# GpSimd subtracts the maximum, ScalarE takes the exp of a batch in two instructions

## The chip, the cores and the metric

The kernel runs on one core of a Trainium2 chip. The metric is the device time of one execution in microseconds; the median of several is compared.

## The reference

A block of a network: a conditioned input projection, a gated linear recurrence ("mixer"), a windowed attention against a paged key/value cache, and a quantised feed-forward part with a gelu. The change lies in the softmax of the attention:

```python
qg = q.reshape(Bx, G, GSZ, Tx, HD)
scores = jnp.einsum('bghtd,bgsd->bghts', qg, k_all) * SCALE
allowed = (kpos <= pos) & (kpos > pos - WINDOW)
scores = jnp.where(allowed, scores, -jnp.inf)
p = jax.nn.softmax(scores, axis=-1)
o = jnp.einsum('bghts,bgsd->bghtd', p, v_all)
```

There are 8 batches of 128 positions, 8 query heads in 4 groups of 32 columns, and a window of 128 keys, so that 256 key columns are enough for each query.

## The kernel before

The program is written engine by engine: each engine has its own list of instructions, and semaphores order them. Up to about 380 us the mixer, its output projection and the normalised queries, keys and values are computed. The last part is a loop over the eight batches in which the stages of several batches overlap: while the attention of batch n is computed, the feed-forward input of batch n - 1 and its output for batches n - 2 and n - 3 run beside it.

For batch n the way of the scores is this. TensorE computes them for all 8 heads (`scores`, 128 x 256 for each head, in PSUM). VectorE takes one head after the other in `masked(n)`: one instruction adds the mask, writes the head's 256 columns into `nwt[:, n % 2]` in SBUF and gives the row maximum `mx`. Then one small instruction makes `nb`, the maximum times -1/16. ScalarE's `exps(n)` runs eight exps of 256 columns in place, each with its head's `nb` as bias. TensorE's `probabilities(n, ...)` turns the 16 blocks of 128 columns in four quarters (each waits for two heads), ScalarE copies each quarter out of PSUM (`probabilities_out`), and `weighted(n)` multiplies with the values.

The order of each engine's list is fixed by hand. In VectorE's loop at step n: `hidden_quantised(n-2)`, `attention_quantised(n-1)`, `turned_out(n-2)`, `input_out(n-1)`, `finished(n-3)`, `masked(n+1)`, `weights_out(n)`. `input_out(n-1)` waits for TensorE's `ffn_input(n-1)`, which stands in TensorE's list behind the third quarter of `probabilities(n)`. In ScalarE's loop: the four evictions of `probabilities_out(n)`, a table load for the gelu, `keys_out(n+2)`, the gelu of batch n - 1, a table load for the exp, `exps(n+1)`.

GpSimd's list in this part holds `written(n)`, two indirect gathers of new keys and values for batch n, eight times, and after some of them `query_products`, which finish the rotation of the last four batches' queries. TensorE's `keys(n)` waits for the gathers of batch n.

Of the kernel before, what the change touches and what calls it, by code (L numbers as in the profile page):

```python
# [21 lines left out]
ALU = mybir.AluOpType  # L22
ACT = mybir.ActivationFunctionType
# [3 lines left out]
B, T, DM = 8, 128, 256  # L27
# [4 lines left out]
DI = H * HP  # L32
# [8 lines left out]
AH, AG, HD = 8, 4, 32  # L41
# [7 lines left out]
NKEY = 2 * WIN  # L49
# [9 lines left out]
SM_SCALE = 1.0 / 16.0  # L59
# [36 lines left out]
def build(nc, d, out):  # L96
    ctx = ExitStack()
    with ctx:
        def sb(name, shape, dt=F32, where=ctx):
            return where.enter_context(nc.sbuf_tensor(name, shape, dt))  # L100

        def sem(name):
            return ctx.enter_context(nc.semaphore(name))

        def sems(names):
            return [sem("s_" + name) for name in names.split()]
# [99 lines left out]

        s_qt, s_qte, s_mask = sems("qt qte mask")

        s_kt, s_kte, s_sc, s_max, s_nb, s_exp = sems("kt kte sc max nb exp")

        s_pt, s_pte, s_sum, s_pv, s_o = sems("pt pte sum pv o")

# [59 lines left out]
        nwt = sb("nwt", [P, 2, DI])  # L272
# [26 lines left out]
        mx = sb("mx", [P, 2, AH])  # L299
        nb = sb("nb", [P, 2, AH])  # L300
# [129 lines left out]
        def _(pool):  # L430
# [154 lines left out]
            for n in range(B):  # L585
                s = n % 2
# [21 lines left out]
            def query_products(m):  # L608

                pool.wait_ge(s_qqn, m - QL + 1)  # L610
                pool.wait_ge(s_qr, 2 * m - 2)
                for t, dst in enumerate((tsin, tcos)):
                    nc.gpsimd.tensor_tensor(
                        dst[:, m % 2, 0:QW].rearrange("p (h e) -> p h e", e=HD),
                        qn[:, m % 2, 0:QW].rearrange("p (h e) -> p h e", e=HD),
                        rot[:, t, m, 0, :, :].rearrange("p u i -> p (u i)").unsqueeze(1).broadcast_to([P, AH, HD]),
                        ALU.mult).then_inc(s_qrot, 1)

            def written(b):

                for hf, dst in enumerate((kv_old, kv_new)):
                    nc.gpsimd.indirect_dma_start(dst[:, b, :], None, new_d,
                                                 bass.IndirectOffsetOnAxis(ap=wini[:, hf, b:b + 1], axis=0),
                                                 bounds_check=TOK - 1, oob_is_err=False).then_inc(s_kv[b], 16)
# [3 lines left out]
            pool.wait_ge(s_newd[0], 16 * B // 2)  # L628
            pool.wait_ge(s_newd[1], 16 * B // 2)
            pool.wait_ge(s_old, 16 * B)  # L630
            for n in range(B):
                written(n)
                if n == 1:
                    query_products(QL)
                    query_products(QL + 1)
                if n in (2, 3):
                    query_products(QL + n)

        @block.scalar
        def _(act):  # L640
# [139 lines left out]
            for n in range(B):  # L780
# [17 lines left out]
                if n in (4, 5):  # L798
# [4 lines left out]
                                         scale=wrms[:, n - 4:n - 3]).then_inc(s_wq, 1)  # L803
# [16 lines left out]
            def exps(n):  # L820

                s = n % 2
                act.wait_ge(s_nb, n + 2 if n else 1)
                for h in range(AH):
                    if n == 0 and h == AH // 2:
                        act.wait_ge(s_nb, 2)
                    sl = slice(h * NKEY, (h + 1) * NKEY)
                    nc.scalar.activation(nwt[:, s, sl], nwt[:, s, sl], ACT.Exp, bias=nb[:, s, h:h + 1],  # L828
                                         scale=SM_SCALE).then_inc(s_exp, 1)
# [22 lines left out]
            keys_out(0)  # L852
            keys_out(1)
            exps(0)
            for n in range(B + 1):
                if n < B:
                    probabilities_out(n, 0, 4)
                    if n:
                        nc.scalar.activation(std[:, 0:1], ones[:, 0:1], ACT.Gelu)
                else:  # L860
                    act.wait_ge(s_xt, B)
                    act.wait_ge(s_h, B - 2)
                    nc.scalar.activation(xqT[:, (B - 1) % 2, :, :].rearrange("p k n -> p (k n)"), bank[:, 7, 0:P].bitcast(F16),
                                         ACT.Identity, bias=magic[:, 2:3]).then_inc(s_xte, 1)
                if n + 2 < B:
                    keys_out(n + 2)
                if n:
                    m = n - 1
                    if m >= 2:
                        act.wait_ge(s_gq, m - 1)  # L870
                    if m < B - 1:
                        act.wait_ge(s_h, m + 1)
                        nc.scalar.activation(hid[:, m % 2, :], bank[:, 5:7, :].rearrange("p a n -> p (a n)"),
                                             ACT.Gelu, scale=back[:, 0, m:m + 1]).then_inc(s_gelu, 1)
                    else:
                        for c in range(2):
                            act.wait_ge(s_h, m + 1 + c)
                            nc.scalar.activation(hid[:, m % 2, c * 512:(c + 1) * 512], bank[:, 5 + c, :],
                                                 ACT.Gelu, scale=back[:, 0, m:m + 1]).then_inc(s_gelu, 1)
                if n + 1 < B:  # L880
                    exps(n + 1)
# [8 lines left out]
        def _(dve):  # L890
# [403 lines left out]
            def masked(n):  # L1294

                s = n % 2
                if n >= 2:
                    dve.wait_ge(s_pt, 4 * n - 4)
                    dve.wait_ge(s_nb, n)
                for h in range(AH):  # L1300
                    dve.wait_ge(s_sc, 4 * n + h // 2 + 1)
                    nc.vector.tensor_tensor_reduce(
                        out=nwt[:, s, h * NKEY:(h + 1) * NKEY], in0=bank[:, 1 + h // 2, (h % 2) * NKEY:(h % 2 + 1) * NKEY],
                        in1=maskb[:, n, :], scale=1.0, scalar=NEG, op0=ALU.add, op1=ALU.max,
                        accum_out=mx[:, s, h:h + 1]).then_inc(s_max, 1)
                    if n == 0 and h == AH // 2 - 1:
                        dve.wait_ge(s_max, AH // 2)
                        nc.vector.tensor_scalar(nb[:, 0, 0:AH // 2], mx[:, 0, 0:AH // 2], -SM_SCALE, None, ALU.mult).then_inc(s_nb, 1)
                dve.wait_ge(s_max, 8 * n + 8)
                if n >= 2:  # L1310
                    dve.wait_ge(s_exp, 8 * n - 8)
                h0 = 0 if n else AH // 2
                nc.vector.tensor_scalar(nb[:, s, h0:AH], mx[:, s, h0:AH], -SM_SCALE, None, ALU.mult).then_inc(s_nb, 1)

# [16 lines left out]
            for n in range(B):  # L1331
                nc.vector.tensor_scalar(maskb[:, n, :], jm, thr[:, n:n + 1], NEG, ALU.is_lt, ALU.mult).then_inc(s_mask, 1)
            dve.wait_ge(s_mask, B)
            masked(0)
            rotate_queries(QL)
            query_scaled(QL + 2)
# [96 lines left out]
            for n in range(B):  # L1433
                if n >= 2:
                    hidden_quantised(n - 2)
                if n:
                    attention_quantised(n - 1)
                if n >= 2:
                    turned_out(n - 2)
                if n:  # L1440
                    input_out(n - 1)
                if n >= 3:
                    finished(n - 3)
                if n + 1 < B:
                    masked(n + 1)
                if n == 0:
                    rotate_queries(QL + 1)
                if n == 1:
                    rotate_queries(QL + 2)
                    rotate_queries(QL + 3)  # L1450
                weights_out(n)
# [499 lines left out]
```

## Time and profile before

| | us |
|---|---|
| median of three executions | 476.25 (475.9 to 476.81) |
| profiled execution, in all | 474.31 |
| its span | 472.5 |
| PE busy | 445.5 (94%) |
| VectorE (DVE) busy | 346.5 (73%) |
| ScalarE (ACT) busy | 240.9 (51%) |
| GpSimd (POOL) busy | 137.2 (29%) |

The shares are means over parts with different limits. The attention loop, from about 380 us on, is a fifth of the span; what counts for the change is which engine ends last there. The granted clock of TensorE is full throughout.

### The profile page before, as it was taken

How to read it: one execution, taken by the hardware profiler on the slowest of the kernel's cores; microseconds unless marked ns; L12 is line 12 of the kernel's file. 1: busy time of each engine (PE TensorE's matmuls, PEld its weight loads, DVE VectorE, ACT ScalarE, POOL GpSimd, SP SyncE). 2: the span in 40 equal slices, each digit the busy share in tenths (PEclk: the TensorE clock that was granted, in tenths of full speed). 3: DMA queues.
4: the chain of work that ended last, by engine and by line, in shares of the span. 5: the costliest groups of instructions: out<-in, count | busy, mean ns of one | idle time of the engine just before them, and what ended most of it. 6: DMA issues, size and time to landing. Idle time of an engine off the chain costs nothing.

```text
span 472.5 us, 9606 instructions
## 1 busy us (share of the span) xinstructions
PE 445.5 (94%) x3490; PEld 362.0 (77%) x3490; DVE 346.5 (73%) x722; ACT 240.9 (51%) x450; POOL 137.2 (29%) x150
## 2 busy tenths in 40 slices
PE   6999999999999999999999999989999888888874
PEld 2579889889889889889789788878888555565552
DVE  1498794995976877967958947964564867899966
ACT  1363554454444534634535534324236468999972
POOL 1774522412502403303303100627431387000000
PEclk9999999999999999999999999999999999999999
DMA  6646334323423521432333100621100111000000
GB/s 230 250 122 219 110 104 89 85 93 89 105 83 78 133 77 57 133 89 79 104 97 75 44 1 1 252 108 34 57 22 13 47 35 51 8 12 23 15 12 33
DMA packets 27050, 38.63 MB, mean 82 GB/s; under 512 B 3013, under 2 KB 22985, under 8 KB 26640
## 3 DMA queue, kind: packets, MB, share of 16 engines
q1 hardware_dynamic: 25616, 35.98, 25.5%
q0 software_dynamic: 1408, 2.33, 1.9%
q8 instruction: 14, 0.23, 0.2%
q14 instruction: 12, 0.10, 0.1%
HBM read 36.96 MB, written 2.23 MB: 83 GB/s over the span
## 4 chain that ended last, share of the span: by engine, by line
PE 79%; ACT 11%; DVE 5%; issue 3%; DMA 1%; POOL 0%; SPq 0%; DVEq 0%; ACTq 0%
PE bank L1608 9%; PE bank L1527 7%; PE bank L1507 7%; PE bank L1575 7%; PE bank L1509 6%; PE bank L1510 6%; PE bank L1542 5%; ACT nwt L828 3%; PE bank L1556 3%; PE bank L1555 3%; PE bank L1554 3%; PE bank L1543 3%; PE bank L1544 3%; PE bank L1566 3%; PE bank L1765 2%
## 5 line engine op out<-in xcount | busy, mean ns | idle before, releaser
L987 DVE TENSOR_TENSOR_SCAN dec<-dec,con 128x1024 f32<-128x1024 f32 x32 | 76.2, 2380 | 1.2 <-DMA dec<-dec_scratch 1.2
L659 ACT COPY bcT<-bank 128x512 f32<-128x512 f32 x64 | 37.6, 588 | 48.8 <-PE bank L1510 48.7
L1608 PE MATMUL bank<-woutT,y_T 128*128 128x257 f32 x256 | 58.0, 380 | 0.0
L696 ACT ACTIVATE sz<-bank 128x512 f32<-128x512 f32 x32 | 19.1, 598 | 73.8 <-PE bank L1544 70.4
L1013 DVE TENSOR_TENSOR gT<-bank,dec 128x512 f32<-128x512 f32 x64 | 40.8, 680 | 21.0 <-PE bank L1527 20.6
L1608 PEld LDWEIGHTS bank<-woutT,y_T 128*128 128x128 f32 x256 | 47.8, 190 | 6.4
L1507 PE MATMUL bank<-h0hi,wbc_hi 128*128 128x512 f32 x128 | 52.5, 410 | 0.0
L1509 PE MATMUL bank<-h0lo,wbc_hi 128*128 128x512 f32 x128 | 50.1, 392 | 0.0
L1510 PE MATMUL bank<-h0hi,wbc_lo 128*128 128x512 f32 x128 | 49.9, 390 | 0.0
L1025 DVE TENSOR_TENSOR ysum<-bank,xd 128x512 f32<-128x512 f32 x32 | 22.1, 690 | 32.2 <-PE bank L1575 22.1
L551 POOL TENSOR_SCALAR woutT<-woutT,gam 128x256 f32<-128x256 f32 x16 | 14.8, 925 | 103.8 <-PE bank L1575 103.8
L1542 PE MATMUL bank<-h0hi,wxz_hi 128*128 128x256 f32 x128 | 39.4, 308 | 0.0
L1527 PE MATMUL bank<-bcT 64*128 64x128 f32 x512 | 37.2, 285 | 0.0
L1554 PE MATMUL bank<-wxz_hi,h0hi 128*128 128x256 f32 x128 | 36.2, 283 | 0.0
L1555 PE MATMUL bank<-wxz_lo,h0hi 128*128 128x256 f32 x128 | 36.2, 283 | 0.0
L1556 PE MATMUL bank<-wxz_hi,h0lo 128*128 128x256 f32 x128 | 36.2, 283 | 0.0
L1527 PEld LDWEIGHTS bank<-bcT 64*128 64x128 f32 x512 | 31.1, 187 | 6.6 <-issue 5.6
L1544 PE MATMUL bank<-h0hi,wxz_lo 128*128 128x256 f32 x128 | 36.1, 282 | 0.0
L1543 PE MATMUL bank<-h0lo,wxz_hi 128*128 128x256 f32 x128 | 36.1, 282 | 0.0
L1575 PE MATMUL bank<-gT,x_sb 128*64 128x128 f32 x512 | 35.0, 279 | 0.1
L1575 PEld LDWEIGHTS bank<-gT,x_sb 128*64 128x64 f32 x512 | 27.3, 136 | 5.5 <-issue 5.2
L1507 PEld LDWEIGHTS bank<-h0hi,wbc_hi 128*128 128x128 f32 x128 | 24.0, 187 | 9.6 <-ACT bcT L659 2.8
(268 smaller groups left out, 1005.7 us busy)
## 6 DMA issues: line engine op xcount, KB each, us to landing
dec<-dec_scratch SPq DMA_DIRECT2D x32, 512.0 KB, 5.1
wbc<-in_wbc SPq DMA_DIRECT2D x8, 512.0 KB, 6.2
wxz<-in_wxz SPq DMA_DIRECT2D x8, 512.0 KB, 3.5
woutT<-in_woutT SPq DMA_DIRECT2D x1, 2080.0 KB, 11.8
nwt<-in_w SPq DMA_DIRECT2D x2, 1024.0 KB, 8.7
x<-in_x SPq DMA_DIRECT2D x2, 512.0 KB, 4.8
newkv_scratch<-kvrow SPq DMA_DIRECT2D x8, 128.0 KB, 1.7
out_x<-y_T SPq DMA_DIRECT2D x8, 128.0 KB, 1.7
```

Source lines behind the costliest of these rows:

```text
L987: nc.vector.tensor_tensor_scan(of, of, eye, 0.0, ALU.mult, ALU.add).then_inc(s_scan, 1)
L1507: nc.tensor.matmul(bank[:, u % 2, :], wbc_hi[:, k, ms], h0hi[:, k, sl], start=k == 0, stop=False)
L1509: nc.tensor.matmul(bank[:, u % 2, :], wbc_hi[:, k, ms], h0lo[:, k, sl], start=False, stop=False)
L1510: last = nc.tensor.matmul(bank[:, u % 2, :], wbc_lo[:, k, ms], h0hi[:, k, sl], start=False, stop=k == KD - 1)
L1527: last = nc.tensor.matmul(bank[:, 2 + 2 * s + e, b * PT + i * T:b * PT + (i + 1) * T], bcT[rows, i, ts], bcT[rows, 2 + i, ts], start=True, ...
L1542: nc.tensor.matmul(to, wxz_hi[:, k, zs], h0hi[:, k, pair], start=k == 0, stop=False)
L1543: nc.tensor.matmul(to, wxz_hi[:, k, zs], h0lo[:, k, pair], start=False, stop=False)
L1554: nc.tensor.matmul(to, h0hi[:, k, ts], wxz_hi[:, k, 0:GW], start=k == 0, stop=False)
L1555: nc.tensor.matmul(to, h0hi[:, k, ts], wxz_lo[:, k, 0:GW], start=False, stop=False)
L1556: last = nc.tensor.matmul(to, h0lo[:, k, ts], wxz_hi[:, k, 0:GW], start=False, stop=k == KD - 1)
L1575: last = nc.tensor.matmul(bank[e * HP:(e + 1) * HP, 6, i * PT + b * T:i * PT + (b + 1) * T], x_sb[:, s, b * GW + h * HP:b * GW + (h + 1) * ...
L1608: last = nc.tensor.matmul(bank[:, 4 + n % 2, 0:DM + 1], y_T[:, c, n * T:(n + 1) * T], woutT[:, c, 0:DM + 1], start=c == 0, stop=c == FT - 1)
```

## The change

For batches 2 to 7 GpSimd subtracts each head's maximum from its 256 masked scores, in place and head by head (`lowered`). ScalarE then runs two exps of 1024 columns each with the scale alone, the first after four heads, the second after eight. VectorE no longer makes `nb` for these batches. Batches 0 and 1 stay as they were. In GpSimd's list `lowered(2)` stands behind `written(4)`, `lowered(3)` behind `written(5)`, and so on; `lowered(6)` and `lowered(7)` end the list.

```diff
--- before.py
+++ after.py
@@ -206,7 +206,7 @@
 
         s_qt, s_qte, s_mask = sems("qt qte mask")
 
-        s_kt, s_kte, s_sc, s_max, s_nb, s_exp = sems("kt kte sc max nb exp")
+        s_kt, s_kte, s_sc, s_max, s_nb, s_sub, s_exp = sems("kt kte sc max nb sub exp")
 
         s_pt, s_pte, s_sum, s_pv, s_o = sems("pt pte sum pv o")
 
@@ -628,13 +628,24 @@
             pool.wait_ge(s_newd[0], 16 * B // 2)
             pool.wait_ge(s_newd[1], 16 * B // 2)
             pool.wait_ge(s_old, 16 * B)
+            def lowered(n):
+
+                for h in range(AH):
+                    of = nwt[:, n % 2, h * NKEY:(h + 1) * NKEY]
+                    pool.wait_ge(s_max, 8 * n + h + 1)
+                    nc.gpsimd.tensor_scalar(of, of, mx[:, n % 2, h:h + 1], None, ALU.subtract).then_inc(s_sub, 1)
+
             for n in range(B):
                 written(n)
+                if n >= 4:
+                    lowered(n - 2)
                 if n == 1:
                     query_products(QL)
                     query_products(QL + 1)
                 if n in (2, 3):
                     query_products(QL + n)
+            lowered(B - 2)
+            lowered(B - 1)
 
         @block.scalar
         def _(act):
@@ -820,6 +831,12 @@
             def exps(n):
 
                 s = n % 2
+                if n >= 2:
+                    for c in range(2):
+                        sl = slice(c * DI // 2, (c + 1) * DI // 2)
+                        act.wait_ge(s_sub, 8 * (n - 2) + 4 * c + 4)
+                        nc.scalar.activation(nwt[:, s, sl], nwt[:, s, sl], ACT.Exp, scale=SM_SCALE).then_inc(s_exp, AH // 2)
+                    return
                 act.wait_ge(s_nb, n + 2 if n else 1)
                 for h in range(AH):
                     if n == 0 and h == AH // 2:
@@ -1296,7 +1313,10 @@
                 s = n % 2
                 if n >= 2:
                     dve.wait_ge(s_pt, 4 * n - 4)
-                    dve.wait_ge(s_nb, n)
+                    if n < 4:
+                        dve.wait_ge(s_nb, n)
+                    else:
+                        dve.wait_ge(s_sub, 8 * (n - 4) + 8)
                 for h in range(AH):
                     dve.wait_ge(s_sc, 4 * n + h // 2 + 1)
                     nc.vector.tensor_tensor_reduce(
@@ -1306,9 +1326,9 @@
                     if n == 0 and h == AH // 2 - 1:
                         dve.wait_ge(s_max, AH // 2)
                         nc.vector.tensor_scalar(nb[:, 0, 0:AH // 2], mx[:, 0, 0:AH // 2], -SM_SCALE, None, ALU.mult).then_inc(s_nb, 1)
+                if n >= 2:
+                    return
                 dve.wait_ge(s_max, 8 * n + 8)
-                if n >= 2:
-                    dve.wait_ge(s_exp, 8 * n - 8)
                 h0 = 0 if n else AH // 2
                 nc.vector.tensor_scalar(nb[:, s, h0:AH], mx[:, s, h0:AH], -SM_SCALE, None, ALU.mult).then_inc(s_nb, 1)
```

## Rows read from the trace of the kernel before

**Rows 1.** The page: the span, and GpSimd's busy tenths in 40 slices.
```profile
span 472.5 us, 9606 instructions
...
POOL 1774522412502403303303100627431387000000
```

**Rows 2.** By stretch: us, busy us (instructions) of PE, PEld, DVE, ACT, POOL; clock; DMA.
```profile
400.00:420.00 20.00, 16.95 (x184) 11.61 (x180) 17.96 (x68) 19.23 (x35) 0.60 (x1) 1.00 0.05 16
```

**Rows 3.** The chain that ended last, one batch: start us, us, what.
```profile
410.78 2.54 ACT nwt L828 x7
...
414.28 0.63 PE bank L1765 x4
```

**Rows 4.** Timeline of the attention loop: start us, us, engine, line, operation [idle before].
```profile
395.19 0.41 DVE L1302 CUSTOM_DVE_ANT_0 nwt<-bank,y_T 128x256 f32<-128x256 f32 x1
...
400.33 3.30 ACT L828 ACTIVATE nwt<-nwt,nb 128x256 f32<-128x256 f32 x8
...
405.23 0.41 DVE L1302 CUSTOM_DVE_ANT_0 nwt<-bank,y_T 128x256 f32<-128x256 f32 x1
...
410.37 3.30 ACT L828 ACTIVATE nwt<-nwt,nb 128x256 f32<-128x256 f32 x8
...
415.06 0.29 DVE L1422 TENSOR_SCALAR y_T<-bank 128x256 bf16<-128x256 f16 x1
...
415.27 0.48 DVE L1430 SCALAR_TENSOR_TENSOR y_T<-bank,back,x 128x256 f32<-128x256 f32 x1
...
415.66 0.41 DVE L1302 CUSTOM_DVE_ANT_0 nwt<-bank,y_T 128x256 f32<-128x256 f32 x1
...
417.98 1.12 ACT L873 ACTIVATE y_T<-bank,back 128x1024 f32<-128x1024 f32 x1
...
418.53 0.17 DVE L1313 TENSOR_SCALAR nb<-mx 128x8 f32<-128x8 f32 x1
...
419.11 1.28 ACT L828 ACT_TABLE_LOAD   x1
419.19 0.45 DVE L1344 STREAM_TRANSPOSE y_T<-bank 128x256 f32<-128x256 f32 x1 [0.49 <-PE bank L1827]
...
420.41 3.30 ACT L828 ACTIVATE nwt<-nwt,nb 128x256 f32<-128x256 f32 x8
...
445.78 0.41 DVE L1302 CUSTOM_DVE_ANT_0 nwt<-bank,y_T 128x256 f32<-128x256 f32 x1
...
450.04 3.30 ACT L828 ACTIVATE nwt<-nwt,nb 128x256 f32<-128x256 f32 x8
```

**Rows 5.** Groups by line and form: busy us, mean ns | idle before.
```profile
L873 ACT ACTIVATE y_T<-bank,back 128x1024 f32<-128x1024 f32 x7 | 7.8, 1115 | 1.5 <-PE bank L1784 1.5
...
L613 POOL TENSOR_TENSOR rbuf<-rbuf,rot 128x256 f32<-128x256 f32 x8 | 5.6, 726 | 0.3 <-DVE rbuf L1198 0.2
...
L665 ACT CAST wbc_hi<-wbc 128x1024 fp32r<-128x1024 f32 x7 | 7.3, 1047 | 0.0
```

**Rows 6.** GpSimd: all of line 551 (ns min/median/max), and two rows of its timeline.
```profile
L551 POOL TENSOR_SCALAR woutT<-woutT,gam x16: 922/925/932, 127.3 to 260.4; 128x256 f32<-128x256 f32 x16
...
379.33 2.77 POOL L613 TENSOR_TENSOR rbuf<-rbuf,rot 128x256 f32<-128x256 f32 x4
...
395.61 1.00 POOL L622 DMA_INDIRECT kv_old<-newkv_scratch,wini  x1 [0.30 <-issue]
```

**Rows 7.** Timeline: GpSimd and VectorE side by side at four places.
```profile
127.20 0.69 DVE L1025 TENSOR_TENSOR ysum<-bank,xd 128x512 f32<-128x512 f32 x1 [0.40 <-PE bank L1575]
...
352.41 1.22 DVE L1266 TENSOR_SCALAR nwt<-nwt 128x2048 f32<-128x2048 f32 x1
352.57 1.78 POOL L602 TENSOR_TENSOR rbuf<-rbuf,rot 128x128 f32<-128x128 f32 x2 [5.88 <-DVE rbuf L1169]
...
368.24 0.88 POOL L602 TENSOR_TENSOR rbuf<-rbuf,rot 128x128 f32<-128x128 f32 x2 [5.22 <-DVE rbuf L1169]
...
422.42 0.75 DVE L1327 TENSOR_SCALAR y_T<-y_T,qscale 128x1024 f32<-128x1024 f32 x1
```

## The prediction

> **What bounds the kernel now.** I read the page first, then the table by stretch of time, then the chain that ended last, and last the timeline of one batch of the attention stage. The page shows GpSimd with nothing in the last six slices, the last 71 us or so [rows 1]. Only the attention stage is touched, from about 395 us on. In the table by stretches ScalarE is busy for 19.23 of 20 us there, VectorE for 17.96, GpSimd for 0.60 [rows 2]: one engine full, one nearly full, one free. The chain confirms it: it runs through ScalarE (the exps hold it longest), leaves it for TensorE's transposes of the probabilities and comes back [rows 3]. So what ends last in a batch is the exps of ScalarE, and the transposes, the ffn input and VectorE's next masking follow on them.
>
> The timeline gives the loop in numbers [rows 4]. I call M the start of a batch's first masking on VectorE and E the end of its last exp. Batch 4 has M = 415.66 and E = 420.41 + 3.30 = 423.71. From E of one batch to M of the next there is always the same work: an eviction by ScalarE, four transposes, two transposes of the ffn input, VectorE's input_out (415.06) and finished (415.27). From E = 413.67 of batch 3 to M = 415.66 of batch 4 that is 1.99 us; for batch 3 it is 1.60 (403.63 to 405.23), since `finished` begins one batch later. None of it is changed. From M to E of the six batches that the change touches, the rows give [rows 4] 8.44 (batch 2: 395.19 to 403.63), 8.44 (batch 3: 405.23 to 413.67), 8.05 (batch 4, and the same 8.06 in batches 5 and 6, which repeat it 10.04 us apart, as 410.37 and 420.41), and 7.56 in batch 7 (445.78 to 453.34, no key eviction before it). Together 48.6 us.
>
> **What the change removes.** Eight exps of 256 columns take 3.30 us. Two of 1024 without a bias have no row; ScalarE's 1024-column passes have: 1.047 for a cast from SBUF, 1.115 for a gelu out of PSUM with a pointer scale [rows 5]. I take 1.05. So 2.1 in place of 3.30, 1.2 us a batch. VectorE loses one `nb` instruction of 0.17 a batch; I cost that at nothing, since right behind it VectorE waits 0.5 us for TensorE's sums, the idle time on its transpose [rows 4]. If that wait were gone it would give 0.2 us a batch.
>
> **What it adds, and where.** GpSimd now stands between the masking and the exp, with eight subtractions in line. The nearest row is its own TENSOR_SCALAR of 128x256 with a pointer scalar, in place: 922 to 932 ns over sixteen of them [rows 6]. Spacing: four independent GpSimd operations of 726 ns [rows 5] took 2.77 us together [rows 6], a step of 0.68, 0.05 less than one lasts; where one waits for another the gap is a few hundredths, and I bound the step by 1.0. So eight subtractions take from 7 x 0.87 + 0.93 = 7.0 us to 8 x 1.0 = 8.0; I take 7 x 0.90 + 0.93 = 7.2. VectorE masks the eight heads in 2.87 us (415.66 to 418.53), 0.36 each, so GpSimd is never short of work after the first head: its 7.2 us are in series.
>
> They also share something with VectorE. Two GpSimd products of 128x128 took 0.88 us alone and 1.78 where VectorE's 1.22 us TENSOR_SCALAR in SBUF (L1266) began just before them [rows 7]; so GpSimd stood for 0.90. In the window of the subtractions VectorE runs one such operation a batch, the quantising of 1024 columns, 0.75 us, at M + 6.8 (422.42 less 415.66) [rows 7]. Scaled it costs GpSimd 0.90 x 0.75 / 1.22 = 0.55; at the most, as it may fall beside a tail. I take 0.4, from 0 to 0.6. The masking itself (PSUM and one SBUF input) I cost at nothing: VectorE's L1025 is of that kind and ran with its 0.69 at 127.20 [rows 7], beside the first of the sixteen (127.3), and none of those was stretched.
> The Trainium skill names this rule (GPSIMD Engine Reference, Key points): the SBUF interfaces are shared, and the conflict is with VectorE instructions in a two-port mode or with two SBUF inputs. By that rule the allowance of 0.4 stays; without it the sum would be 2.4 us lower.
>
> New M to E: the first mask 0.42 with the read of its maximum, handover 0.08, subtractions 7.2, the allowance 0.4, handover 0.05, the second exp of 1024 columns 1.05: 9.2 us. Bounds: 0.5 + 7.0 + 0 + 0.05 + 1.05 = 8.6 and 0.5 + 8.0 + 0.6 + 0.05 + 1.1 = 10.25.
> Nothing else ends later in that span. The first exp needs four subtractions (M + 4.1). ScalarE is free from its gelu at M + 3.44 (419.10) anyhow. Even if its 1.28 us table load comes only after the wait, the first exp ends at M + 6.4, well ahead of the last subtraction at M + 8.1. So the gain of 1.2 on ScalarE turns into idle time.
>
> **Moved in GpSimd's queue.** The four gathers of `written(5)` and `written(6)`, and the two of `written(7)`, are now issued between the subtractions of neighbouring batches. Two gathers take 1.0 us each with 0.30 between [rows 6], 2.6 with what lies around them. After the last subtraction of a batch, the next maximum comes 1.1 (exp) + 1.60 or 1.99 + 0.5 = 3.2 or 3.6 us later. Slack 0.6 and 1.0, so I cost them at nothing; without the slack each would cost up to 2.6, three times. `keys` wants their data a batch later, some 8 us. `masked(n)` waits for the subtractions of two batches ago, long done.
>
> **The sum.** M of batch 2 stays at 395.19, and each delay passes on to the next M: 6 x 9.2 - 48.6 = +6.6 us. After the last exp the way to the end is all dependent work (evictions, weighted, hidden, gelu), so the whole passes through. The profiled execution has a span of 472.5 and 474.31 in all; the median of the three timed ones is 476.25, 1.9 above it. I add the difference to the median: 482.9. By the bounds: 6 x 8.6 - 48.6 = +3.0 (479.3) and 6 x 10.25 - 48.6 = +12.9 (489.1).
>
> **Rivals.**
> A, the collision is worse: VectorE stands too. Its L1266 case shows GpSimd standing; where GpSimd came first, VectorE would. The shared operations of VectorE at M + 6.3 to M + 8 are short ones and the 0.75 quantising; if that begins only when GpSimd is through (M + 8.1), the next M comes at least 3.3 us later, as now (422.42 to 415.66 + 10.04), at M + 11.4 against my 11.2. With short operations stretched as well it is near M + 12. That gives five batches x 0.2 to 0.8 more: +7.6 to +10.6, and with the high bound of the subtractions up to +13: 484 to 489. For: VectorE has only 2 us idle in 20 [rows 2]. Against: the row of the subtraction never stretched. Chance 0.15.
> B, the gathers get in the way: slack 0.6 is used up and `lowered` starts late, by 1 us or so at three batches: 486. Chance 0.03.
> C, faster: a subtraction is quicker than its neighbour's row. The point from which it decides is M to E = 48.6 / 6 = 8.1, eight subtractions in 6.1 us with the allowance or 6.5 without, 0.76 to 0.81 each. Then VectorE is the next bound: its chain from M to M is 10.04 less the 0.5 wait and the 0.2 of `nb`, 9.3. That gives -1.3 at batch 2 and -0.7 at each of five more, about -5: 471.5. For: nothing but the missing row. Against: sixteen rows within 10 ns. Chance 0.06.
> The Trainium skill has a rule that would bring this about (GPSIMD Engine Reference, Engine selection): a one-input elementwise operation on GpSimd is "roughly line-rate". The trace does not agree: 0.925 us stand for 256 columns, and VectorE's quantising of 1024 takes 0.75.
> D, no change: a subtraction comes out at 0.80 and nothing collides, M to E within 0.15 of 8.1 (6 x 0.15 is the 0.9 us that can be told). Chance 0.05.
> My forecast, GpSimd in series as summed: 0.71.
>
> **Numbers.** A measurement of this kernel tells about 0.2%, 0.95 us, from no change. Slower by more: 0.71 + 0.15 + 0.03 = 0.89. Same: 0.05. Faster: 0.06. The forecast's own range is 479.3 to 487; with most of A and B it reaches 488.5. The low end, 478.8, is just under its lower bound; C and D and the rest of A are left out, under 2 in 10.
>
> **What would show it.** Right: ScalarE waits for GpSimd before the second exp in batches 2 to 7, 1 to 2 us each; GpSimd's eight subtractions without a gap; M to M near 11.2 us in place of 10.04; GpSimd's line in the chain with some 45 us; two exps near 1.05 each; the tail after the last exp as long as now, 19.2 us (472.5 less 453.34). Wrong: a subtraction away from 0.93; VectorE's quantising stretched beyond 0.75 us (A); a gather between two batches that ends after the first maximum (B); ScalarE still full (C).

## The result, and the profile after

The changed kernel takes 483.48 us (482.44 to 483.94, four executions) against 476.53 us of the kernel before (also four, one more than above): a ratio of 1.0154, 95% interval 1.0126 to 1.0183, so slower by about 7 us. The forecast was 482.9. The profiled execution took 483.37 us with a span of 481.6.

The page of the changed kernel: busy time of ScalarE and GpSimd, the 40 slices of GpSimd, the chain by engine and line, and the group of the subtractions (busy us, mean ns, idle before).

```profile
PE 448.1 (93%) x3483; PEld 363.9 (76%) x3490; DVE 346.9 (72%) x716; ACT 234.0 (49%) x414; POOL 184.1 (38%) x198
...
POOL 1784612604303303213113001555311759886620
...
PE 78%; POOL 9%; DVE 5%; issue 4%; ACT 3%; DMA 1%; POOLq 0%; SPq 0%; ACTq 0%; DVEq 0%
...
L636 POOL TENSOR_SCALAR nwt<-nwt,mx 128x256 f32<-128x256 f32 x48 | 45.3, 958 | 14.5 <-DVE mx L1322 14.5
```

GpSimd, empty in the last six slices before [rows 1], is now busy there until the tail begins, for eight tenths and more of two of the slices. Its 9% of the chain are 43 us, almost all of its 45.3 us of subtractions. ScalarE is busy 7 us less in all, and its share of the chain fell from 11% to 3%.

The stretch that answers to [rows 2], and three stretches that show TensorE's granted clock (the column after the five engines):

```profile
385.00:390.00 5.00, 4.54 (x33) 3.26 (x36) 3.07 (x19) 3.43 (x8) 4.38 (x6) 0.78 0.16 54
...
400.00:420.00 20.00, 15.32 (x158) 10.73 (x156) 17.01 (x59) 15.41 (x20) 17.51 (x19) 1.00 0.08 22
...
474.00:476.00 2.00, 1.65 (x12) 1.15 (x13) 1.44 (x7) 0.41 (x2) 0.00 (x0) 0.50 0.00 0
476.00:478.00 2.00, 2.00 (x13) 1.45 (x12) 0.91 (x2) 0.57 (x1) 0.00 (x0) 0.50 0.00 0
```

ScalarE went from 19.23 to 15.41 us in 20, GpSimd from 0.60 to 17.51. The fullest engine is another one.

The timeline of batch 3, the same places as in [rows 4]: first mask, subtractions, gelu, table load, first exp, quantising, second exp, the two gathers of batch 6, the first mask of batch 4 and its first subtraction.

```profile
407.43 0.41 DVE L1322 CUSTOM_DVE_ANT_0 nwt<-bank,y_T 128x256 f32<-128x256 f32 x1
...
407.96 7.23 POOL L636 TENSOR_SCALAR nwt<-nwt,mx 128x256 f32<-128x256 f32 x8 [0.71 <-DVE mx L1322]
...
410.14 1.12 ACT L890 ACTIVATE y_T<-bank,back 128x1024 f32<-128x1024 f32 x1
...
411.66 1.28 ACT L838 ACT_TABLE_LOAD   x1 [0.40 <-POOL nwt L636]
...
412.96 1.06 ACT L838 ACTIVATE nwt<-nwt 128x1024 f32<-128x1024 f32 x1
...
414.79 0.95 DVE L1347 TENSOR_SCALAR y_T<-y_T,qscale 128x1024 f32<-128x1024 f32 x1
...
415.28 1.06 ACT L838 ACTIVATE nwt<-nwt 128x1024 f32<-128x1024 f32 x1 [1.27 <-POOL nwt L636]
415.35 1.35 POOL L622 DMA_INDIRECT kv_old<-newkv_scratch,wini  x1 [0.17 <-issue]
...
417.01 1.01 POOL L622 DMA_INDIRECT kv_new<-newkv_scratch,wini  x1 [0.30 <-issue]
...
418.33 0.42 DVE L1322 CUSTOM_DVE_ANT_0 nwt<-bank,y_T 128x256 f32<-128x256 f32 x1
...
418.86 7.57 POOL L636 TENSOR_SCALAR nwt<-nwt,mx 128x256 f32<-128x256 f32 x8 [0.84 <-DVE mx L1322]
```

With M the start of a batch's first mask and E the end of its last exp: M = 407.43, E = 415.28 + 1.06 = 416.34, the next M = 418.33. From E to M it is 1.99 us as before. From M to E it is 8.91, before 8.44. Over batches 2 to 7 the values are 9.45, 8.91, 9.25, 9.26, 9.23, 9.23: together 55.3 us against the 48.6 of before, 6.7 us more. From M to M it is 11.24 us in the steady part, before 10.04.

The whole, by stretches of the profiled executions: M of batch 2 came 1.2 us later than before (396.38 less 395.19); from there to E of batch 7 it is 64.9 in place of 58.2, +6.7; and from there to the end 20.3 in place of 19.2. The 1.2 and the 1.1 stand where the granted clock was below full, which it was in no such stretch of the profiled execution before. Two later runs show that they belong to the clock and not to the change. With eight short exps behind the same subtractions, profiled at a clock of 1.00 throughout, M of batch 2 is 395.33 and the way from E of batch 7 to the end 19.0 us (its lines stand with that experiment). And the kernel before with its keys moved, where the clock fell in this stretch too, has M of batch 2 at 396.63. Timed executions of the kernel before show a mean granted clock of 0.986 to 1.0, those of the changed one 0.989 to 0.996, so the medians, 6.95 us apart, hold little of it. Comparing the two profiled spans (9.1 us apart) would overstate the change.

### The profile page after: what moved, and what is told of

Read it like the earlier page. It is cut to its first block, busy times and chain, and to the rows that moved or that the text cites. A ratio compares the mean times of both kernels' runs of the same rounds, so it can differ in the third digit from the quotient of the medians.

```text
span 481.6 us, 9611 instructions
## 1 busy us (share of the span) xinstructions
PE 448.1 (93%) x3483; PEld 363.9 (76%) x3490; DVE 346.9 (72%) x716; ACT 234.0 (49%) x414; POOL 184.1 (38%) x198
## 4 chain that ended last, share of the span: by engine, by line
PE 78%; POOL 9%; DVE 5%; issue 4%; ACT 3%; DMA 1%; POOLq 0%; SPq 0%; ACTq 0%; DVEq 0%
PE bank L1628 9%; POOL nwt L636 9%; PE bank L1547 7%; PE bank L1527 7%; PE bank L1595 6%; PE bank L1529 6%; PE bank L1530 6%; PE bank L1562 4%; PE bank L1576 3%; PE bank L1575 3%; PE bank L1574 3%; PE bank L1563 3%; PE bank L1564 3%; PE bank L1586 3%; PE bank L1785 2%
## 5 line engine op out<-in xcount | busy, mean ns | idle before, releaser
L636 POOL TENSOR_SCALAR nwt<-nwt,mx 128x256 f32<-128x256 f32 x48 | 45.3, 958 | 14.5 <-DVE mx L1322 14.5
```

What stands on the lines that cost most here:

```text
L636: nc.gpsimd.tensor_scalar(of, of, mx[:, n % 2, h:h + 1], None, ALU.subtract).then_inc(s_sub, 1)
```

## The experiments

Ratios are to the kernel before, run beside each on the same chip. It had medians of 475.8 to 476.5 us on the several occasions, so a difference of two medians from different occasions is uncertain by some 0.7 us. The changed kernel was timed on an occasion of its own. "The loop" is the time from M to M in the steady part.

**Leave the subtraction out.** VectorE's wait for the subtractions goes with it.
```diff
             def lowered(n):
-                for h in range(AH): ...
+                return
...
-                        act.wait_ge(s_sub, 8 * (n - 2) + 4 * c + 4)
-                        nc.scalar.activation(nwt[:, s, sl], nwt[:, s, sl], ACT.Exp, scale=SM_SCALE).then_inc(s_exp, AH // 2)
+                        act.wait_ge(s_max, 8 * n + 4 * c + 4)
+                        nc.scalar.activation(nwt[:, s, sl], nwt[:, s, sl], ACT.Exp, scale=SM_SCALE / 64).then_inc(s_exp, AH // 2)
```


> The changed kernel with the subtraction left out for batches 2 to 7: ScalarE's two exps of 1024 columns wait for VectorE's maxima alone and use a scale 64 times smaller so that nothing overflows. Theory (GpSimd's eight subtractions stand in series on the path): they cost all of the loss and hide the gain of the merged exps. Without them VectorE is the next bound with 9.3 us from one masking to the next in place of 11.2: -1.3 at batch 2 and -0.7 at each of five more against the kernel before, about -5 us, 471 to 472. Rival (the merged exps are themselves slow or the table load behind the wait costs its 1.28): not faster than the kernel before, 476 to 478.


Measured 475.25 us, ratio 0.9965 (0.9943 to 0.9987). The subtractions do cost all of the loss. But the gain that they hide is 1.1 us by the medians (0.6 to 2.7 by the interval) and not 5: a miss in size. The loop falls from 11.24 to 9.79 us and stops there, not at the 9.3 that I had worked out for VectorE. Its chain over one batch (start us, us, what):

```profile
427.73 1.02 PE bank L1799 x4
428.75 1.86 PE bank L1842 x32
430.61 1.07 PE bank L1743 x16
431.69 0.72 issue
432.41 1.03 PE bank L1860 x8
433.44 0.86 PE bank L1788 x4
434.31 0.87 PE bank L1780 x8
435.18 0.45 PE bank L1811 x8
435.63 0.51 PE bank L1780 x4
436.14 0.16 PE bank L1764 x2
436.30 0.44 PE bank L1780 x4
436.75 0.06 issue
436.81 0.63 PE bank L1729 x4
```

The chain stays on TensorE: hidden, weighted, scores, a stand of 0.72 us for VectorE's `weights_out` (it appears as "issue"), then ffn_output, attention_out, the probabilities in between with rounded and ffn_input, and keys. That is 9.79 us, just under the 10.04 that the exps set before. A second bound lay 0.25 us a batch below the first.

**Eight short exps behind the subtractions.**
```diff
-                    for c in range(2):
-                        sl = slice(c * DI // 2, (c + 1) * DI // 2)
-                        act.wait_ge(s_sub, 8 * (n - 2) + 4 * c + 4)
-                        nc.scalar.activation(...).then_inc(s_exp, AH // 2)
+                    for h in range(AH):
+                        sl = slice(h * NKEY, (h + 1) * NKEY)
+                        act.wait_ge(s_sub, 8 * (n - 2) + h + 1)
+                        nc.scalar.activation(nwt[:, s, sl], nwt[:, s, sl], ACT.Exp, scale=SM_SCALE).then_inc(s_exp, 1)
```


> The changed kernel with eight exps of 256 columns without a bias, each waiting for its own head's subtraction, in place of two of 1024. Theory: what ends last is the last subtraction and the exp behind it; that exp is 0.42 long in place of 1.06, so each of six batches ends 0.6 us earlier, -3.8 us against the changed kernel: 479.5 to 480. ScalarE is busy longer and that costs nothing. Rival (ScalarE's work is on the path and the merging gives back 1.2 us a batch): slower than the changed kernel by up to 7 us, 484 to 490.


Measured 479.77 us, ratio 1.0074 (1.0052 to 1.0097), in the range of the theory. ScalarE in one batch (the last exp alone, with its wait):

```profile
431.77 1.95 ACT L838 ACTIVATE nwt<-nwt 128x256 f32<-128x256 f32 x6
433.91 0.42 ACT L838 ACTIVATE nwt<-nwt 128x256 f32<-128x256 f32 x1 [0.20 <-POOL nwt L636]
435.16 0.42 ACT L838 ACTIVATE nwt<-nwt 128x256 f32<-128x256 f32 x1 [0.83 <-POOL nwt L636]
```

Behind the last subtraction 0.42 us of exp is left in place of 1.06. The loop is 10.54 us, 0.7 less than with merged exps. With a slow producer in front, merging is a loss of its own. The same profiled execution has TensorE's full clock throughout; its first mask of batch 2 and its last exp are the lines used above:

```profile
core 0: 475.6 us, clock 1.000
...
395.33 0.41 DVE L1322 CUSTOM_DVE_ANT_0 nwt<-bank,y_T 128x256 f32<-128x256 f32 x1
...
456.21 0.42 ACT L838 ACTIVATE nwt<-nwt 128x256 f32<-128x256 f32 x1 [0.83 <-POOL nwt L636]
```

**The two-input form of the subtraction.**
```diff
-                    nc.gpsimd.tensor_scalar(of, of, mx[:, n % 2, h:h + 1], None, ALU.subtract).then_inc(s_sub, 1)
+                    nc.gpsimd.tensor_tensor(of, of, mx[:, n % 2, h:h + 1].broadcast_to([P, NKEY]), ALU.subtract).then_inc(s_sub, 1)
```


> The changed kernel with each of GpSimd's subtractions as a two-input operation, the maximum broadcast along the 256 columns, in place of the one-input operation with a pointer scalar. In the kernel before, the two-input form took 0.72 us for 128x256 in a step of 0.69, the one-input form 0.925 in a step of 0.90. Theory (the length of the eight in series decides): 5.6 us in place of 7.2, so -1.5 us a batch down to where VectorE bounds at 9.3 from masking to masking: -9 to -11 against the changed kernel, 472 to 475, faster than before. Rival (collision with VectorE decides; two inputs collide more): gain of less than 4 us, 479 or more.


Measured 475.59 us, ratio 0.998 (0.9962 to 0.9998); the loop is 9.79 us. One batch:

```profile
428.22 4.60 POOL L636 TENSOR_TENSOR nwt<-nwt,mx 128x256 f32<-128x256 f32 x8 [2.71 <-DVE mx L1322]
...
431.04 1.28 ACT L838 ACT_TABLE_LOAD   x1
432.34 2.00 ACT L838 ACTIVATE nwt<-nwt 128x1024 f32<-128x1024 f32 x2
```

The eight now take 4.60 us, a microsecond less than the 5.6 expected. They end at 432.8, in the middle of ScalarE's exps, which no longer wait for them. The whole loss of 7 us hung on the length of this one instruction, 0.92 against 0.61 us. The time is a little above the expected 472 to 475, since the bound behind it is 9.79 and not 9.3.


> The two-input subtraction once more, beside the other two on one chip: 475 to 476, 0.5 us below the kernel before; loop 9.79 us.


The repeat, on another occasion: 476.27 us, ratio 1.0005 (0.9987 to 1.0023), loop 9.79 us again. The 0.5 us below the kernel before, which the first comparison had suggested, didn't come back. Together the two say that this version is level with the kernel before within about 0.4%.

**Take the collision away.** VectorE's quantising of the hidden layer writes 2 of 1024 columns from batch 2 on.
```diff
+                if which and n >= 2:
+                    src, dst = src[:, 0:2], dst[:, 0:2]
                 nc.vector.tensor_scalar(dst, src, qscale[:, which, n:n + 1], WORD_MAGIC, ALU.mult, ALU.add).then_inc(done, 1)
```


> The changed kernel, but VectorE's quantising of the hidden layer for batches 2 to 6 writes 2 of the 1024 columns (the rest keeps the words of an earlier batch). It is the one long VectorE operation that falls among the subtractions. Theory (collision is a small term, 0.35 us of GpSimd a batch, and VectorE has slack): the eight subtractions take 7.2 us in batches 4 to 7 in place of 7.6, -1.4 to -1.6 us in all, 481.5 to 482.5. Rival A (VectorE stands as well and its queue sets the next masking): -3 us or more, 480.5 or less.


Measured 481.12 us, ratio 1.0107 (1.0075 to 1.0138). The eight subtractions of a steady batch:

```profile
428.31 7.23 POOL L636 TENSOR_SCALAR nwt<-nwt,mx 128x256 f32<-128x256 f32 x8 [1.10 <-DVE mx L1322]
```

7.23 in place of 7.57, and from M to E 8.90 in place of 9.25: the collision costs GpSimd 0.35 us in each of four batches, 1.4 us. The median is 2.4 us lower than the changed kernel's, of which the loop explains the 1.4; it lies between the two expected ranges, 0.4 us under the theory's and 0.6 over rival A's. The six times of this kernel spread over 3 us with the granted clock, so I read nothing into the rest: the loop decides, and it gives the theory's 1.4. VectorE is held up too: in the changed kernel its 0.75 us operation [rows 7] reads

```profile
L1347 DVE TENSOR_SCALAR y_T<-y_T,qscale x6: 893/1070/1091, 403.5 to 458.8; 128x1024 f32<-128x1024 f32 x6
```

0.14 to 0.34 us longer. VectorE waits for TensorE soon after, so that costs nothing. On GpSimd one subtraction of the eight is stretched, the last: below in the changed kernel's batch 4, then the same place in this run with VectorE's two columns.

```profile
425.17 1.26 POOL L636 TENSOR_SCALAR nwt<-nwt,mx 128x256 f32<-128x256 f32 x1
...
423.65 0.56 DVE L1349 TENSOR_SCALAR y_T<-y_T,qscale 128x2 f32<-128x2 f32 x1
...
423.72 0.91 POOL L636 TENSOR_SCALAR nwt<-nwt,mx 128x256 f32<-128x256 f32 x1
```

GpSimd is free of the collision here, VectorE isn't: two columns still take it 0.56 us, where an operation on one column just before it takes 0.15.

**Half and half.** The first four heads as before (VectorE makes their `nb` behind the fourth mask), the last four through GpSimd.
```diff
-                for h in range(AH):
+                for h in range(AH // 2, AH):
...
+                    act.wait_ge(s_nb, n + 2)
+                    for h in range(AH // 2):
+                        nc.scalar.activation(..., ACT.Exp, bias=nb[:, s, h:h + 1], scale=SM_SCALE).then_inc(s_exp, 1)
+                    act.wait_ge(s_sub, 4 * (n - 2) + 4)
+                    nc.scalar.activation(nwt[:, s, DI // 2:DI], ..., ACT.Exp, scale=SM_SCALE).then_inc(s_exp, AH // 2)
```


> Batches 2 to 7: the first four heads as in the kernel before (VectorE makes their bias, ScalarE four exps of 256 columns with it), the last four through GpSimd's one-input subtraction and one exp of 1024. Theory (what ends last is the sum in series; GpSimd's four subtractions now run while ScalarE is busy with gelu, table load and the first four exps): last subtraction ends at masking + 5.6, ScalarE is ready at + 6.4, the last exp ends at + 7.5 or earlier, and the loop falls to the 9.79 us from masking to masking that the run without subtraction showed, where TensorE's list bounds: 474.5 to 476. Rival (VectorE's extra bias instruction with its wait for the maxima, 0.3 to 0.5 us a batch, lands on the loop): 476.5 to 478.


Measured 475.93 us, ratio 1.0012 (0.9991 to 1.0034); the loop is 9.79 us and M to E 7.28. GpSimd's slow form does no harm if its work is halved and ends early enough. The time is level with the kernel before.

**All gathers ahead of the subtractions.**
```diff
             for n in range(B):
                 written(n)
-                if n >= 4:
-                    lowered(n - 2)
...
-            lowered(B - 2)
-            lowered(B - 1)
+            for n in range(2, B):
+                lowered(n)
```


> The changed kernel with all sixteen gathers of GpSimd's queue issued ahead of the first subtraction, none between the subtractions of two batches. Theory (the gathers between batches end 0.7 to 0.8 us before the next first maximum, so they cost nothing): the same time, 482.5 to 484, and the loop unchanged at 11.24 us. Rival B (they delay the subtractions): 2 us or more faster; 481 or less.


Measured 488.53 us, ratio 1.0281 (1.0238 to 1.0325), 5 us more than the changed kernel: a miss, though not towards rival B. The queue shows why:

```profile
400.13 0.99 POOL L622 DMA_INDIRECT kv_new<-newkv_scratch,wini  x1 [0.30 <-issue]
401.15 7.89 POOL L636 TENSOR_SCALAR nwt<-nwt,mx 128x256 f32<-128x256 f32 x8
```

Batch 2's first maximum was there at about 396.1 (M = 395.71), but the last gather ended only at 401.1. M to E of batch 2 is 14.49 in place of 9.45, the 5 us that were measured. From batch 3 on the loop is as in the changed kernel (8.89, then 9.24 four times). So the gathers between batches cost nothing, as predicted, and the interleaving that the change chose is worth 5 us. I had looked at the place from which I took them, and not at the one where I put them.

**The table load ahead of the wait.**
```diff
                 if n >= 2:
+                    nc.scalar.activation(std[:, 1:2], ones[:, 0:1], ACT.Exp)
                     for c in range(2):
```


> The changed kernel with a one-column exp in front of the first wait for the subtractions, so that the table load of 1.28 us runs right behind the gelu and not behind the wait. Theory (the first exp ends 1.6 us before the last subtraction in any case): the same time, 482.5 to 484, loop 11.24 us. Rival (the table load behind the wait is part of the loss): faster by up to 1.28 x 6 = 7 us, 476 to 481.


Measured 484.43 us, ratio 1.0204 (1.0157 to 1.025); the loop is 11.24 us. No gain: the second exp only waits longer,

```profile
438.00 1.06 ACT L839 ACTIVATE nwt<-nwt 128x1024 f32<-128x1024 f32 x1 [2.29 <-POOL nwt L636]
```

2.29 us in place of 1.27 to 1.61. The median is 0.4 us above the expected range, with M to E of all six batches within 0.01 of the changed kernel's; its four executions lie 4 us apart (482.24 to 486.27), with granted clocks from 0.996 to 0.979.

**Two-input form with eight exps.** The diffs of the second and third experiment together.


> The two-input subtraction together with eight exps of 256 columns without a bias (0.407 us each). It asks whether merging the exps is worth anything once GpSimd is short. Theory: ScalarE is ready at masking + 4.7 and eight exps take some 2.6 us, so they end at + 7.3, the next masking could begin at + 9.3, and TensorE's list (9.79) still bounds: the same as with two exps, 475 to 476.3. Rival (the merged exps are what gained): slower than with two exps by 0.5 us a batch, 478 or more.


Measured 475.67 us, ratio 0.9994 (0.997 to 1.0017); M to E is 7.18 against 6.63 with two exps, the loop 9.79 in both. The merging by itself, once GpSimd is short, saves 0.55 us on ScalarE and nothing in the time.

**Fill TensorE's stand with keys.** On top of the two-input form, and on the kernel before alone.
```diff
                     scores(n + 1)
+                if n >= 2 and n + 2 < B:
+                    keys(n + 2)
...
                 probabilities(n, 3, 4)
-                if n + 2 < B:
+                if n < 2:
                     keys(n + 2)
```
ScalarE's `keys_out` moves in the same way, from behind the evictions to the front of them, and two waits on bank 0 follow.


> The two-input subtraction (one instruction for each head, two exps), and in TensorE's list keys(n + 2) of batches 4 to 7 moved from behind the probabilities to behind the scores, where TensorE stood 0.72 us for the attention output; ScalarE's keys_out follows, ahead of the evictions. Theory (with the exps out of the way TensorE's list with that wait is the loop of 9.79 us): 0.65 us less in each of the four or five batches from there on, 9.15 to 9.4 us from masking to masking, about 2 to 3 us faster than without the move, 472.5 to 474, faster than both kernels. Rival (VectorE or ScalarE bounds the loop as well): no change against 475.6.

> The kernel before with the same move of keys and nothing else. Theory (there ScalarE's eight exps with a bias bound the loop): no gain, loop 10.04 us, within 1 us of the kernel before. Rival (TensorE's list bounded before as well): 2 us or more faster.


Measured 475.5 us, ratio 0.9981 (0.9961 to 1.0001), and 476.01 us, ratio 1.0 (0.9983 to 1.0018). The second is as expected, with a loop of 10.03 us. Its M to E fell from 8.05 to 7.57, since keys_out left that piece, and the loop didn't follow. That fits ScalarE's list as a whole setting the pace before the change (19.23 of 20 us busy [rows 2], 19.22 in this run). The first is a miss: the loop is 9.79 us once more. Its chain over the same places as above:

```profile
429.14 1.86 PE bank L1849 x32
431.00 1.07 PE bank L1750 x16
432.08 0.59 PE bank L1736 x4
432.67 0.13 issue
432.80 1.03 PE bank L1867 x8
...
437.18 0.59 ACT y_T L862
437.77 0.14 issue
437.91 1.02 PE bank L1806 x4
```

The stand of 0.72 is filled with keys (0.59). But where keys had been, TensorE now waits for ScalarE's eviction of the last quarter (0.59 and 0.14) before `hidden`, which keys had covered. So 9.79 is not TensorE's list as a sum of work. By this chain it is a ring through three engines: hidden, weighted, VectorE's weights_out, attention_out, probabilities, the last eviction. Keys fits into either of its two gaps and shortens neither. What would shorten the ring was not tried, so the ring itself is read from the chains and not shown by a run that breaks it. No version that computes the whole result was faster than the kernel before in a way that held: the two-input form was by 0.2% (interval up to 0.9998) the first time and not the second.

## Why the prediction was right, step by step

- **GpSimd's eight subtractions in series** (7.2 us and 0.4 for the collision): 7.23 in batch 3 and 7.57 in the steady batches, against 7.6. Right; left out, or in a shorter form, the loss is gone.
- **The collision**: 0.35 us where 0.4 was taken (0.55 scaled), in batches 4 to 7. In batch 3 VectorE's operation met only the end of the last subtraction and GpSimd lost nothing; in batch 2 it lost 0.54. Together 1.9 us, where the sum had 6 x 0.4 = 2.4. Its place, VectorE's quantising, is right for the steady batches. VectorE is slowed as well, as rival A had it, but by 0.3 us in a place where it has slack. The masking was costed at nothing, and the subtractions beside it took 0.91 to 0.93 us: right.
- **The exps**: 1.06 us each against 1.05.
- **M to E** of 9.2 us: 9.23 to 9.26 in four of the six batches, 8.91 and 9.45 in the others. Batch 2 has 7.77 us of subtractions: its last took 1.27 us beside the quantising, and its fourth 1.10 us while VectorE's last rotation of queries ran (four operations with two SBUF inputs, 0.90 us from 399.13), which the prediction had not listed. The sum of +6.6 us came out at +6.7 in the loop and +6.95 in the median. That it agrees so closely is in part luck: the collision came out 0.5 us below its 2.4, and the handovers about as much above theirs (0.62 us a batch for 0.55).
- **The gathers and the table load hidden**: both right. GpSimd stood idle for 0.71 us between the last gather and the first subtraction of batch 3 and for 0.84 before batch 4, where slacks of 0.6 and 1.0 had been worked out; the first of the two gathers before batch 4 took 1.35 us and not 1.0.
- **M of batch 2 stays, and the tail is as long as now**: in the profiled execution of the changed kernel both missed, by 1.2 and 1.1 us, where the granted clock was at half for part of either stretch. At full clock, in the run with eight short exps, they are 395.33 and 19.0 us against 395.19 and 19.2. The step is right; what it left out is the clock.
- **Rival C's time** (471.5) was wrong in size: the bound behind the exps is 9.79 and not 9.3. I had added up VectorE's chain and left out the ring that TensorE closes. The forecast didn't rest on it. Had the subtraction been as short as 0.61, I should have promised 5 us and seen none or one.

Of the Trainium skill's rule on one-input operations (GPSIMD Engine Reference, Engine selection) the runs show the opposite order: here the one-input form with a pointer scalar took 0.92 us and the two-input form 0.61 on the same 256 columns. The Trainium skill's rule on shared interfaces (GPSIMD Engine Reference, Key points) fits: VectorE's operations with two SBUF inputs, in batch 2, met a subtraction that took 1.10 us in place of 0.91, and the masking, with one SBUF input, stretched none. VectorE's quantising and a subtraction each ran about 0.3 us longer when they met.

## What to carry to other kernels

A step inserted between producer and consumer costs its whole length in series if it is slower than the producer, whatever it saves behind it; count it from the first item that is ready to the last that is done. Merging the consumer's instructions makes that worse, since the last one can start only when everything is there. Before promising a gain, look for the second bound: here it lay 0.25 us under the first, and took nearly the whole of a saving of 1.4 us a batch (M to E 8.05 before, 6.63 without the subtractions).

## What was not expected of the hardware

- GpSimd's TENSOR_TENSOR with the second input broadcast from one column: 0.605 to 0.715 us for 128x256, median 0.612; its TENSOR_SCALAR with a pointer to the same column: 0.912 to 1.270, median 0.918.
- Short exps without a bias: 0.407 us for 256 columns and a step of 0.31 between starts (six in 1.95), where with a bias it is 0.497 and 0.40 (eight in 3.30).
- Two columns on VectorE took 0.56 us beside a GpSimd subtraction, with GpSimd's own time unchanged.
- The granted clock of TensorE fell to its lower level (1.2 of 2.4 GHz) for part of the stretch from 380 to 390 us and again in the tail in the profiled execution of the changed kernel. Of 29 executions of the kernel before in one comparison the one at a mean clock of 1.0 took 474.4 us, the median of those at 0.996 was 475.9, and of those at 0.986 it was 478.1. What makes it fall is not shown: from 380 to 390 us TensorE was busy for 8.72 us in the changed kernel, where it fell, and for 8.46 in the kernel before, where it did not. A difference of up to 3.7 us between two single executions can be that alone.
- One of the 22 timed executions of the two-input form with two exps took 2453.57 us, at a mean granted clock of 1.0. No trace of it is on record and its cause is open; the medians hardly feel it.
